# Cross-attention with queries on the partitions instead of keys, in a decoder layer on eight cores

## The edit

The first pass, SHIFT, the blocks with keys on the partitions, GpSimd's sums and the inverse over 128 x 400 are gone. Each head u (16 in all) now has full scores (three matmuls per half of the keys, then the mask) with the queries on the partitions, in two PSUM banks; VectorE takes the maximum and scales it, ScalarE takes the exponential with the maximum as its bias and the row sum as a by-product, VectorE scales the rows by the reciprocal of the sum, TensorE transposes them in seven pieces into the same two PSUM banks, ScalarE copies them out, and the values are weighed once per group. Two pairs of banks are used in turn. For query panels 2 to 4, ScalarE instead of VectorE scales the normed rows, and VectorE adds the two rotated parts ahead of a single transpose.

```diff
-    def maxima(g, h):
...
-    def keyed(n):
...
-    def total(g):
...
+    def scores(u):
+        g, h = u // GRP, u % GRP
+        if h == 0:
             pe.wait_ge(c.h_lo, g + 2)
...
+        if u >= 2:
+            pe.wait_ge(c.et_made, u - 1)
+        at = slice(h * T, (h + 1) * T)
+        qh, ql = c.QTH[:, g % 2, at], c.QTL[:, g % 2, at]
+        for n, lo in enumerate((0, KEYS - CUT)):
+            out = c.PS[0:T, SCORE_BANK[u % 2] + n, 0:CUT]
+            kh, kl = c.KTH[:, g, lo:lo + CUT], c.KTL[:, g, lo:lo + CUT]
+            pe.matmul(out, qh, kh, start=True, stop=False)
+            pe.matmul(out, ql, kh, start=False, stop=False)
+            pe.matmul(out, qh, kl, start=False, stop=n == 0)
+        pe.matmul(out[:, CUT - MASKED:], c.SAME[:], c.AHEAD[:], start=False,
+                  stop=True).then_inc(c.s_raw, 1)
+
+    def turned(u):
+        pe.wait_ge(c.e_scaled, u + 1)
+        for b in range(KB):
+            rows = KEY_ROWS[b]
+            mm = pe.transpose(c.PS[0:rows, SCORE_BANK[u % 2] + b // 4,
+                                   b % 4 * T:(b % 4 + 1) * T],
+                              c.E[:, u % 2, KEY_AT[b]:KEY_AT[b] + rows], c.ID[0:T, 0:T])
+        mm.then_inc(c.e_turned, 1)
+
+    def weigh(g):
+        pe.wait_ge(c.et_made, GRP * (g + 1))
...
+        for b in range(KB):
+            rows = KEY_ROWS[b]
+            pe.matmul(c.PS[:, VALUE_BANK[g % 2], 0:GT], c.V[0:rows, g, b, :], c.ET[0:rows, b, :],
+                      start=b == 0, stop=b == KB - 1).then_inc(c.weighed, 1)
...
+    half_panel(C_SELF + 8, 0, 0, lambda k: scores(0) if k == 2 else None)
+    half_panel(C_SELF + 8, 1, 0, lambda k: scores(1) if k == 1 else None)
+    query_blocks(QUERY_AT[0], QUERY_AT[1])
+    turned(0)
+    for u in range(1, GRP * KV_N):
+        g, h = u // GRP, u % GRP
+        if u + 1 < GRP * KV_N:
+            scores(u + 1)
+        if g == 0:
+            query_blocks(QUERY_AT[h], QUERY_AT[h + 1])
+        elif h == 0:
+            weigh(g - 1)
         else:
+            output_blocks(g - 1, OUTPUT_AT[g - 1][h - 1], OUTPUT_AT[g - 1][h])
+        if u in (1, 5, 9):
+            heads_turned(2 + g)
+        turned(u)
+    output_blocks(KV_N - 2, 5, 6)
+    weigh(KV_N - 1)
+    output_blocks(KV_N - 2, 6, 2 * CK)
...
@@ scalar_program @@
+    def exponential(u):
+        act.wait_ge(c.less_made, u + 1)
...
+        act.activation(c.E[:, u % 2, :].rearrange("t (n k) -> t n k", n=2), both, ACT.Exp,
+                       bias=c.LESS[:, u % 2:u % 2 + 1], scale=SCALE,
+                       accum_out=c.TOTAL[:, u % 2:u % 2 + 1]).then_inc(c.e_made, 1)
+
+    def turned_copied(u):
+        g, h = u // GRP, u % GRP
+        act.wait_ge(c.e_turned, u + 1)
...
+        for n, (lo, hi) in enumerate(((0, 4), (4, KB))):
+            ins = act.activation(c.ET[:, lo:hi, h * T:(h + 1) * T],
+                                 c.PS[:, SCORE_BANK[u % 2] + n, 0:(hi - lo) * T]
+                                 .rearrange("p (b t) -> p b t", t=T), ACT.Copy)
+        ins.then_inc(c.et_made, 1)
...
         if step == C_SELF + 10:
             head_squares(3)
+            exponential(0)
...
+    for u in range(GRP * KV_N):
+        if u + 1 < GRP * KV_N:
+            exponential(u + 1)
+        turned_copied(u)
...
@@ vector_program @@
+    def maximum(u):
+        a = SCORE_BANK[u % 2]
+        dve.wait_ge(c.s_raw, u + 1)
+        dve.tensor_reduce(c.NM[:, u % 2:u % 2 + 1], c.PS[0:T, a:a + 2, 0:CUT], AX.XY, ALU.max,
                           negate=True).then_inc(c.maxed, 1)
+        dve.wait_ge(c.maxed, u + 1)
+        dve.tensor_scalar(c.LESS[:, u % 2:u % 2 + 1], c.NM[:, u % 2:u % 2 + 1], SCALE, None,
+                          ALU.mult).then_inc(c.less_made, 1)
+
+    def scaled(u):
+        dve.wait_ge(c.e_made, u + 1)
+        dve.reciprocal(c.INV[:, u % 2:u % 2 + 1],
+                       c.TOTAL[:, u % 2:u % 2 + 1]).then_inc(c.inv_made, 1)
+        dve.wait_ge(c.inv_made, u + 1)
+        dve.tensor_scalar(c.E[:, u % 2, :], c.E[:, u % 2, :], c.INV[:, u % 2:u % 2 + 1], None,
+                          ALU.mult).then_inc(c.e_scaled, 1)
...
+    for u in range(GRP * KV_N):
+        if u:
+            scaled(u)
...
+        if u and u + 1 < GRP * KV_N:
+            maximum(u + 1)
...
```

More of the change, by code:

```diff
@@ L45 @@
 MORE_N = 4
-RING = 3
 GROUP = 2 * KEYS + KB * HD
@@ L167, in allocate @@
         c.MASK = far("MASK", [T, T])
-        c.SAME = far("SAME", [T, GRP, T], F32R)
+        c.SAME = far("SAME", [T, T], F32R)
         c.AHEAD = far("AHEAD", [T, MASKED], F32R)
[L170 to L175, removed]
+        c.NM, c.LESS = far("NM", [T, 2]), far("LESS", [T, 2])
+        c.TOTAL, c.INV = far("TOTAL", [T, 2]), far("INV", [T, 2])
+        c.E, c.ET = far("E", [T, 2, KEYS]), far("ET", [P, KB, GT])
+        with ExitStack() as inner:
+            c.OF = inner.enter_context(nc.sbuf_tensor("OF", [P, 2, GT], F32))
         c.OH, c.OL = far("OH", [P, 2, GT], F32R), far("OL", [P, 2, GT], F32R)
@@ L215, in semaphores @@
     c.h_parts, c.h_turned, c.h_hi = sem("h_parts"), sem("h_turned"), sem("h_hi")
+    c.h_added = sem("h_added")
     c.h_lo, c.mask_made, c.self_made = sem("h_lo"), sem("mask_made"), sem("self_made")
[L217 to L222, removed]
+    c.s_raw, c.maxed, c.less_made = sem("s_raw"), sem("maxed"), sem("less_made")
+    c.e_made, c.inv_made, c.e_scaled = sem("e_made"), sem("inv_made"), sem("e_scaled")
+    c.e_turned, c.et_made, c.weighed = sem("e_turned"), sem("et_made"), sem("weighed")
+    c.oh_made, c.ol_made = sem("oh_made"), sem("ol_made")
     c.gate_on, c.hid_made, c.hid_turned, c.hid_hi = (
@@ L435 @@
 LN_LAST = (C_LATE - 1, C_FFN - 1, C_END - 1)
-HEAD_BANKS = (0, 2, 3, 0, 1)
+HEAD_BANKS = (0, 2, 4, 0, 1)
 HEAD_CHUNK = (C_SELF + 1, C_SELF + 3, C_SELF + 7, C_SELF + 9, C_SELF + 11)
[L441 to L447, removed]
+SCORE_BANK = (6, 2)
+QUERY_AT = (0, 2, 4, 6, 8)
+OUTPUT_AT = ((0, 3, 6, 8), (0, 3, 6, 8), (0, 2, 4, 5))
+HI_AT = {6: C_AWO + 4, 8: C_AWO + 5, 10: C_AWO + 6, 12: C_AWO + 7}
+VECTOR_AT = {7: C_AWO + 4, 9: C_AWO + 5, 11: C_AWO + 6, 13: C_AWO + 7}
+HEAD_TURN = (5, 3, 5, 5, 4)
+VALUE_BANK = (4, 5)
 SCALE = float(HD) ** -0.5
@@ L512, in gpsimd_program @@
                            ALU.mult).then_inc(c.tables_made, 1)
[L514 to L528, removed]
 def layernorm_vector(c, dve, i, split):
@@ L812, in head_root, with head_normed @@
         root(c, act, f"head{e}", T, QUAD)
+    def head_normed(e):
+        act.wait_ge(c.newton, sum(newton_steps(x) for x in ROOTS
+                                  if ROOTS[x] <= ROOTS[f"head{e}"]))
+        act.wait_ge(c.h_parts, 3 * e)
+        for h in range(QUAD):
+            cols = slice(h * HD, (h + 1) * HD)
+            ins = act.activation(c.QN[:, cols], c.PS[0:T, HEAD_BANKS[e], cols], ACT.Copy,
+                                 scale=c.ROOT[0:T, root_cols(f"head{e}", QUAD)][:, h:h + 1])
+        ins.then_inc(c.h_scaled, 1)
+    def exponential(u):
+        act.wait_ge(c.less_made, u + 1)
+        if u >= 2:
+            act.wait_ge(c.e_turned, u - 1)
+        src = c.PS[0:T, SCORE_BANK[u % 2], :]
+        both = bass.AP(tensor=src.tensor, offset=src.offset,
+                       ap=[list(src.ap[0]), [W + CUT - KEYS // 2, 2], [1, KEYS // 2]])
+        act.activation(c.E[:, u % 2, :].rearrange("t (n k) -> t n k", n=2), both, ACT.Exp,
[4 more added lines that the diff above has]
+        act.wait_ge(c.e_turned, u + 1)
+        if h == 0 and g:
+            act.wait_ge(c.weighed, KB * g)
+        for n, (lo, hi) in enumerate(((0, 4), (4, KB))):
[3 more added lines that the diff above has]
+        ins.then_inc(c.et_made, 1)
     def head_hi(e):
@@ L821, in head_hi @@
         if e > 2:
-            act.wait_ge(c.s_raw, KB * (e - 2))
+            act.wait_ge(c.s_raw, GRP * (e - 2))
         act.activation(c.QTH[:, (e - 1) % 2, :], src, ACT.Copy).then_inc(c.h_hi, 1)
@@ L835, in scalar_program @@
             act.activation(c.AHEAD[:, MASKED - T:], c.MASK[:], ACT.Copy).then_inc(c.mask_made, 1)
-            for h in range(GRP):
-                act.activation(c.SAME[:, h, :], c.ID[0:T, 0:T], ACT.Copy).then_inc(c.mask_made, 1)
-            act.activation(c.ONER[:], c.ONES[0:T, :], ACT.Copy).then_inc(c.mask_made, 1)
+            act.activation(c.SAME[:], c.ID[0:T, 0:T], ACT.Copy).then_inc(c.mask_made, 1)
         if step == C_SELF + 4:
@@ L852, in scalar_program @@
             head_root(2)
+            head_normed(2)
         if step == C_SELF + 10:
             head_squares(3)
[L856 to L866, removed]
+            exponential(0)
@@ L868, in output_hi @@
     def output_hi(g):
-        if g in PLAIN_GROUPS:
-            return
-        act.wait_ge(c.o_made, 2 * g + 2)
+        act.wait_ge(c.weighed, KB * (g + 1))
         if g >= 2:
             act.wait_ge(c.chunk_used, C_AWO + 2 * (g - 2) + 2)
[L874 to L904, removed]
+        act.activation((c.OF if g in PLAIN_GROUPS else c.OH)[:, g % 2, :],
```

(218 more changed lines are left out.)

## The computation

```python
q = rms_norm((x @ wq).reshape(B, L, 16, 128), q_norm_w)      # L = 100
k = (x @ wk).reshape(B, L, 4, 128); v = (x @ wv).reshape(B, L, 4, 128)
k_ctx = rms_norm(h_ctx_kv @ wk_ctx ...); v_ctx = h_ctx_kv @ wv_ctx   # T = 722
q = q * cos + rotate_half(q) * sin
k_full = jnp.concatenate([k_ctx, k], axis=1)                 # 822 keys
scores = jnp.einsum('blhd,bmhd->bhlm', q, k_full) * scale + mask
probs = jax.nn.softmax(scores, axis=-1)
out = jnp.einsum('bhlm,bmhd->blhd', probs, v_full)
return out.reshape(B, L, 2048) @ wo
```

## Where the time went without the edit

| | |
|---|---|
| time, median of 3 runs | 443.39 us (443.07 to 444.46) |
| the profiled execution's own time | 443.99 us |
| span of its slowest core | 442.2 us |
| TensorE busy | 431.6 us (98% of the span) |
| VectorE / ScalarE / GpSimd busy | 333.2 / 271.1 / 33.5 us |
| chain that ended last | TensorE 92%, VectorE 3%, DMA 2% |
| row maximum of a head (L1115), 100 x 824 | 16 times, mean 1012 ns |

### Profiler output for the unedited kernel

The page is one execution under the profiler, slowest core; times in us unless marked ns, Lnnn a source line. Parts: engine busy times, 40 slices in busy tenths (PEclk is TensorE's granted clock), DMA queues, the critical chain, the costliest instruction groups (busy, mean ns, idle before and its releaser), DMA issues.

```text
span 442.2 us, 5084 instructions; the slowest of 8 cores (440.5 to 442.2 us)
## 1 busy us (share of the span) xinstructions
PE 431.6 (98%) x1978; PEld 313.7 (71%) x1978; DVE 333.2 (75%) x326; ACT 271.1 (61%) x316; POOL 33.5 (8%) x33
## 2 busy tenths in 40 slices
PE   8999999999999999999899999999999999999993
PEld 7777887777777776677676666687777777777772
DVE  1553573999699598899775666589998987987964
ACT  3552435878878974695235435269777767767751
POOL 0000000000000001000134254600000000000000
PEclk9999999999999999999999999999999999999998
DMA  7999705999999999999608263597999999999301
GB/s 224 303 323 319 247 1 176 323 327 339 345 343 343 347 328 334 332 340 346 222 0 285 70 217 125 205 330 290 331 341 324 333 341 352 345 344 317 110 1 37
DMA packets 19512, 116.74 MB, mean 264 GB/s; under 512 B 3428, under 2 KB 4012, under 8 KB 6048
## 3 DMA queue, kind: packets, MB, share of 16 engines
q1 hardware_dynamic: 19378, 116.21, 78.1%
q10 hardware_dynamic: 110, 0.20, 0.1%
HBM read 116.00 MB, written 0.41 MB: 263 GB/s over the span
## 4 chain that ended last, share of the span: by engine, by line
PE 92%; DVE 3%; DMA 2%; POOL 1%; ACT 1%; issue 0%; POOLq 0%; SPq 0%; DVEq 0%
PE PS L367 17%; PE PS L368 17%; PE PS L371 17%; PE PS L338 5%; PE PS L339 5%; PE PS L340 5%; PE PS L1237 4%; PE PS L1469 3%; PE PS L1498 3%; DMA CR<-context_dram 2%; PE PS L621 2%; POOL TOTAL L524 1%; PE PS L1445 1%; PE PS L1452 1%; PE PS L1454 1%; PE PS L1453 1%
## 5 line engine op out<-in xcount | busy, mean ns | idle before, releaser
L319 DVE TENSOR_TENSOR LO<-RAW,HI 128x2048 fp32r<-128x2048 f32 x83 | 187.2, 2284 | 15.8 <-ACT HI L312 15.8
L312 ACT ACTIVATE HI<-RAW 128x2048 fp32r<-128x2048 f32 x83 | 158.3, 1916 | 50.3 <-PE PS L371 34.6
L367 PE MATMUL PS<-HI,XH 128*100 128x512 f32 x240 | 95.6, 399 | 0.0
L368 PE MATMUL PS<-HI,XL 128*100 128x512 f32 x240 | 94.5, 394 | 0.0
L371 PE MATMUL PS<-LO,XH 128*100 128x512 f32 x204 | 55.3, 392 | 0.0
L367 PEld LDWEIGHTS PS<-HI,XH 128*100 128x100 f32 x240 | 39.5, 164 | 15.6
L368 PEld LDWEIGHTS PS<-HI,XL 128*100 128x100 f32 x240 | 39.4, 164 | 15.3
L371 PEld LDWEIGHTS PS<-LO,XH 128*100 128x100 f32 x204 | 33.5, 164 | 13.9
L319 DVE TENSOR_TENSOR MORE_LO<-MORE_RAW,HI 128x2048 fp32r<-128x2048 f32 x16 | 37.4, 2340 | 2.0 <-ACT HI L312 2.0
L312 ACT ACTIVATE HI<-MORE_RAW 128x2048 fp32r<-128x2048 f32 x16 | 30.8, 1924 | 9.3 <-PE PS L371 8.2
L865 ACT ACTIVATE E<-PS 128x400 f32<-128x400 f32 (+2 forms) x28 | 14.1, 503 | 30.2 <-PE PS L1454 30.2
(11 more groups left out here) (184 smaller groups left out, 645.2 us busy)
## 6 DMA issues: line engine op xcount, KB each, us to landing
RAW<-weights_dram SPq DMA_DIRECT2D x89, 1024.0 KB, 11.1
MORE_RAW<-weights_dram SPq DMA_DIRECT2D x16, 1024.0 KB, 9.9
CR<-context_dram SPq DMA_DIRECT2D x7, 361.0 KB, 12.7
RAW<-weights_dram SPq DMA_DIRECT2D x4, 256.0 KB, 8.0
XT<-x_t_dram SPq DMA_DIRECT2D x1, 400.0 KB, 13.9
R<-x_dram SPq DMA_DIRECT2D x1, 400.0 KB
CX<-context_dram SPq DMA_DIRECT2D x1, 328.0 KB, 13.9
DECAY<-decay_dram SPq DMA_DIRECT2D x1, 312.5 KB
```

Of the source, the lines that this page charges most:

```text
L312: act.activation(c.HI[:, hi_slot(chunk), :], raw, ACT.Copy).then_inc(c.w_hi, 1)
L319: dve.tensor_tensor(low, raw, c.HI[:, hi_slot(chunk), :].bitcast(F32), ALU.subtract).then_inc(c.w_lo, 1)
L367: pe.matmul(out, xh(k), wh, start=first and k == 0, stop=False, skip_group_check=True)
L368: pe.matmul(out, xl(k), wh, start=False, stop=False, skip_group_check=True)
```

## Forecast, written ahead of the run

The prediction took TensorE to set the pace around the change: 443.4 us, less 6.5 of saved work and waits, plus 24.5 of new waits, about 461; it forecast 460 us, range 451 to 469, slower at 0.91.

## Measured

Slower: a run takes 4.0% more time than it did.

The changed kernel takes 461.44 us (median of 4 runs, 460.73 to 462.03) against 443.23 us for the kernel before on the same chip: a ratio of 1.0405 (95% interval 1.0377 to 1.0432), some 18 us slower. The profiled execution took 460.93 us, its slowest core spanned 459.1 us. In some executions two or more cores of a die show a lower granted clock and a longer span, whatever the kernel; ratios and comparisons leave such executions out, and where every execution of a kernel has such cores, the cores of the other die are compared.

The account below looks back on a forecast made before the run.

Parts of the forecast that it names:

- TensorE sets the pace, and the stage's loss arrives at the end almost whole: After the attention TensorE is busy without a gap, so the attention stage's gain or loss reaches the end almost whole.
- TensorE saves some 3.5 us of work: TensorE's work per attention group falls from 8.1 to 7.5 us; with half of three query panels' transposes, some 3.5 us disappear.
- About 3 us of waits for row maxima go as well: In the attention, about 3 us of waits for maxima disappear along with the saved TensorE work.
- 1.2 us per head for the copies, 1.7 where little other work stands between, 18 us in all: Scores of head u+2 wait 1.2 us for ScalarE's copies, 14 heads; about 1.7 with under 1.8 us other work; some 18 us.
- 5 us at the first two heads, whose exponential stands behind a panel's squares, 1.5 at the end: New attention waits: about 5 us at the first two heads, exponential behind a panel's squares, and about 1.5 at the end.
- The rival, that the waits run under TensorE's own queue of blocks and the time falls to about 438 us: New attention waits largely run under TensorE's queue of blocks, only saved work shows: about 438 us; chance of faster 0.06.

## Looking back

### Why the forecast of a slower kernel was right, and which of its terms were off

The forecast was 460 us (range 451 to 469); 461.44 was measured, against 443.23 for the kernel before. Its mechanism, waits of TensorE for ScalarE's copies, is the one that the runs show; several of its terms were off. **The main cause of the 18 us is the place of TensorE's wait for ScalarE's copies: the order alone is worth 10.7 us.** The scores of head u+2 go into the PSUM banks from which ScalarE must first copy the transposes of head u, and they stand in TensorE's program directly behind these transposes. TensorE waits there 14 times, 14.7 us in the records, 0.91 us or more each. With the projection blocks moved between transposes and scores, and ScalarE's copy ahead of the next exponential, and nothing else changed, the kernel took 450.76 us and the waits for copies fell to 3.6 us. With each copy made longer by a repeat of its second half it took 468.48 us, and these waits grew to 21.1.

The Trainium skill, page "TensorE: Matmul & The Clock Gate", section "Step-by-step: what each phase is for", says that the matmuls stay in program order and only weight loads are pulled ahead. The trace agrees: 2.6 us of projection blocks follow the scores in the program, and none ran in the gap of 0.91 us ahead of these; with the order changed, projection blocks ran there.

Point by point:

- *TensorE sets the pace, and the stage's loss arrives at the end almost whole:* borne out. A matmul behind the attention starts 17.2 us later, the span ends 16.9 us later.
- *TensorE saves some 3.5 us of work:* near, as far as the traces tell. With both edits (the order, and the first exponential moved ahead) 7.1 us of recorded waits stayed against 1.4 before, yet the kernel lost only some 2.4 us, so about 3 us of work are gone. TensorE's busy time says the same: 427.0 to 429.0 us over the eight cores with both edits, where the clock did not fall, against 430.3 to 431.6 before. The parts of this saving were not measured one by one.
- *About 3 us of waits for row maxima go as well:* mis-sized. The matmuls' record before the change holds 0.6 us on the maxima and 0.6 on the SHIFT that is made of them, 1.4 us of waits in all. The view of the line that waits for the maxima adds up to 2.7 us because it counts 2.1 us as well that stand in the weight loads' own record.
- *1.2 us per head for the copies, 1.7 where little other work stands between, 18 us in all:* the mechanism and the sum hold, the growth to 1.7 does not. After the first head, the records show 0.91 to 1.17 us, without the part that the modelled end of the transposes hides. A head with the same blocks took 5.66 us with the wait and 4.43 with the order changed, so 1.23, which makes an estimated 17 us for 14 heads. The exponential (0.95 us, and 0.20 to read the sum out) was mostly done before the transposes ended.
- *5 us at the first two heads, whose exponential stands behind a panel's squares, 1.5 at the end:* 2.5 us and the excess of the first copy wait (2.06 against 0.91) were recorded at the start, some 3.6; 0.76 at the end. Both terms were too large. A wait for the query panel's low part added 0.8 us that the forecast did not name.
- *What the forecast missed:* the granted clock. On the slowest core TensorE was busy 0.96 us of 5.5 around the first head's transposes, and then ran 4.94 us at 0.50 of full speed. Seven score matmuls took 2.39 us there against 1.29 to 1.34 behind the next two waits, the six projection matmuls 2.56 against 1.39, so about 2.2 us were lost. With the first exponential moved ahead, on top of the other order, the kernel took 446.42 instead of 450.76 us and the clock stayed at 1.00.
- *The rival, that the waits run under TensorE's own queue of blocks and the time falls to about 438 us* (the saved 6.5 us taken from 443.4 give 436.9): not so, since the blocks stand ahead of the transposes and not behind them. Where the order was changed, ten of the 14 waits for copies went.

So it is in part luck that the total came so close: the terms at the start and the end, 6.5 us forecast and some 4.4 recorded, stand against the clock's 2.2 and the low part's 0.8, which were missing. The last 2.4 us against the kernel before are left together with the 7.1 us of waits that both edits leave: the first head, and three heads whose transposes stand behind a weighing of the values, still go straight from transposes to scores. Moving these was not tried, so that these waits make up the 2.4 us is not shown.

### What to carry to other kernels

Two sets of banks in turn do not overlap anything by themselves: look at what stands between the instruction that fills a bank and the one that needs it emptied, on the engine that is full, and put independent work there. The Trainium skill, "Perfetto Trace Analysis", section "Matmuls", advises to "rotate through different PSUM banks so the ACT/DVE evacuation of one overlaps the next group's matmuls"; here the banks did rotate, and 10.7 us of the 18 were only a matter of the order of transposes, projection blocks and copies. A count of busy time would have shown the change as equal (431.6 us of TensorE on both sides), so count the handovers on the path of the full engine as well.

### What the runs showed of the hardware that was not expected

A pause that is not long by itself cost more than its length. On the slowest core of the changed kernel TensorE waited 2.48 us, worked 0.8 us on seven transposes, and waited 2.06 us. Some 0.4 us into this second wait its clock fell to the lower level, 1.2 GHz (a granted clock of 0.56 from 216.0 to 216.4 us, then 0.50), and it was back at 1.00 by 223.0 us. With the order changed alone, TensorE was busy 2.11 us of the 5.5 from 212.2 to 217.7 us (0.96 in the changed kernel; waits of 2.49 and 0.91), and the clock of the slowest core fell just the same, about as the transposes ended (0.82 from 216.0 to 216.4 us), ahead of most of the second wait:

```profile
212.20:217.70 5.50, 2.11 (x12) 1.29 (x11) 2.93 (x7) 3.60 (x15) 0.00 (x0) 0.87 0.82 298
217.70:222.64 4.94, 4.94 (x21) 4.30 (x21) 3.23 (x9) 1.86 (x8) 0.00 (x0) 0.50 0.00 0
```

The cores of one execution differ in this. In the changed kernel four cores have a mean granted clock of 0.991 to 0.994 and spans of 457.0 to 457.9 us, the other four, which stay at the lower level for longer, 0.987 to 0.988 and 458.4 to 459.1. With the order changed alone, the clock of one core did not fall at all after the same two waits (0.996, and the shortest span, 445.9 us against up to 449.2). So the pause does not bring the fall every time, but the slowest core, which sets the time, had it in both kernels. With 3.87 and 4.59 us busy in that stretch, in the kernel with only the first exponential moved ahead and in the one with both edits, the clock stayed at the upper level, 2.4 GHz. The many waits of 0.9 to 1.2 us later in the changed kernel's stage, one every 4.5 to 8 us, left it there too (1.00 from 224 to 310 us). The Trainium skill, "TensorE: Matmul & The Clock Gate", section "What's actually happening", puts it so: "the default state is throttled, and activity releases the throttle"; the rows agree in so far as the clock fell where TensorE did little and rose again while it worked. Transposes were cheap: seven of them, 100 rows by 822 columns, took TensorE 0.6 us from the first start to the start of the next work.
